# A Mamba layer with top-1 experts on one core: a ring of 16 token tiles, sliced output products, A folded into the exponential, a smaller tile table

### What does this kernel compute?

```python
xn = layernorm(x)                                    # (32, 512, 256)
# Mamba branch: DI = 512 channels, DS = 64 states
x_in, z = split(xn @ W_in.T); xc = silu(causal_conv4(x_in) + conv_b)
Bm, Cm, dt = split(xc @ W_x.T); dt = softplus(dt)     # 64, 64 and 1 per token
A = -exp(A_log)                                       # (64,)
h_t = exp(A * dt_t) * h_{t-1} + x_t * (B_t * dt_t)     # per channel and state
y_t = sum_s h_t[:, s] * C_t[s]
y = (y + xc * D) * silu(z); mamba = y @ W_out.T
# expert branch: 16384 tokens, 8 experts, one per token
e = argmax(xn @ gate_w + gate_b)
experts = xn @ expert_w[e] + expert_b[e]
return x + mamba + experts
```

### What was edited?

- Expert stage: the ring has 16 slots in place of 8, TensorE turns three tiles ahead through four PSUM banks and four copies, the loops on TensorE, VectorE, GpSimd and SyncE are written out, TensorE and VectorE read one table entry per tile (for the tile eight later) and SyncE still reads eight at once. The xs part of a slot is loaded again as soon as it is turned and its token numbers are copied; only the rs part waits for the scatter.
- The tile table is computed with tiles on partitions (128 x 2 values) in place of 136 values in a row, goes through DRAM into one row, and the zero block for the pads is filled by GpSimd.
- `product_out` is cut into six parts of four matmuls; one part follows each of the twelve exponents, and the last two products follow `rank`.
- The exponents are matmuls of dt (high and low part, repeated over the states), and A is the per-partition scale of the exponential. ScalarE widens the high part.
- The logits are turned by transposes in place of products with the identity.
- VectorE's `route_count` comes after `gate_y(n, 1, 3)` in place of before it; GpSimd's product B*dt*C has a tile of its own.

```diff
-TILE_RING = 8
+TILE_GROUP = 8
+TILE_RING = 16
+TURN_AHEAD = 3
...
-            with sp_eng.Fori(0, NT // TILE_RING - 1) as i:
-                row = of_tiles(mybir.EngineType.SP, i * TILE_RING + TILE_RING, NR - P)
-                for r in range(TILE_RING):
-
-                    sp_eng.wait_ge(out_sent[r], i * 16 + 16)
-                    load_xs(row[r], r)
-                    load_rs(row[r], r)
+            for first in range(TILE_RING, NT, TILE_GROUP):
+                row = of_tiles(mybir.EngineType.SP, 0, first, NR - P)
+                for t in range(first, first + TILE_GROUP):
+
+                    sp_eng.wait_ge(t_turned, t - TILE_RING + 1)
+                    sp_eng.wait_ge(t_tok, t - TILE_RING + 1)
+                    load_xs(row[t - first], t % TILE_RING)
+
+                    sp_eng.wait_ge(out_sent[t % TILE_RING], t // TILE_RING * 16)
+                    load_rs(row[t - first], t % TILE_RING)
...
             def turn_logits(m):
-                after(pe, stage_copied, m.count(STAGE, B_LOGIT + 2))
                 ps = stage.begin(m, STAGE, B_LGT)
+                pass_waits(pe, pe_passed)
                 for q in range(QB):
-                    ins = pe.matmul(ps[:, q * E:(q + 1) * E], lgt[:, q // KB, q % KB * P:(q % KB + 1) * P],
-                                    ident[0:E, 0:E], start=True, stop=True)
+                    ins = pe.transpose(ps[:, q * E:(q + 1) * E], lgt[:, q // KB, q % KB * P:(q % KB + 1) * P],
+                                       ident[0:E, 0:E])
...
-            def product_out(n, o):
+            def product_out(n, o, part):
...
+                terms = [(g, w, c) for c in range(CD) for g, w in ((hi, wout_hi), (lo, wout_hi), (hi, wout_lo))]
+                for k in range(part % 3 * CD, part % 3 * CD + CD):
+                    g, w, c = terms[k]
+                    ins = pe.matmul(ps[:, s * DM:(s + 1) * DM], g[:, c, :], w[:, c, :], start=(k == 0), stop=(k == 3 * CD - 1))
+                if part == 5:
+                    ins.then_inc(yout_full, 1)
...
                 for e in range(12):
                     if do_ab:
                         exponents(m, e)
-                    if do_cd and e % 4 == 3:
-                        product_out(n, e // 4)
+                    if do_cd:
+                        product_out(n, e // 6, e % 6)
                 if do_ab:
                     rank(m)
                 if do_cd:
-                    product_out(n, 3)
+                    for part in range(12):
+                        product_out(n, 2 + part // 6, part % 6)
...
+            for t in range(TURN_AHEAD):
+                turn_tile(t)
+            for t in range(NT):
+                if t + TURN_AHEAD < NT:
+
+                    turn_tile(t + TURN_AHEAD)
+                pe.wait_ge(t_copied, t + 1)
+
+                pe.wait_ge(t_sum, t + 1)
+                for k in range(KD):
+                    ins = pe.matmul(prod[t % 4][:, 0:DM], xt_t[t % 4][:, k * P:(k + 1) * P],
+                                    ew_sb[:, bass.ds(col[t % TILE_GROUP] + k * DM, DM)], start=(k == 0), stop=(k == KD - 1))
+                ins.then_inc(t_product, 1)
+                if t + TILE_GROUP < NT:
+                    col[t % TILE_GROUP] = tile_column(t + TILE_GROUP)
...
+                    act.activation(wide_hi[:, :, :], dt_hi[:, :].bitcast(F32).unsqueeze(2).to_broadcast([P, QB, DS]),
+                                   ACT.Copy).then_inc(wide_ready, 1)
...
-                               bank(m, B_EXP + e)[:, 0:t * P].rearrange("p (t n) -> p t n", n=P), ACT.Exp)
+                               bank(m, B_EXP + e)[:, 0:t * P].rearrange("p (t n) -> p t n", n=P), ACT.Exp,
+                               scale=a_col[:, 0:1])
...
-            for e in range(E):
-                ch.last()
-                ch.did(dve.scalar_tensor_tensor(e_j, tile_no, end[:, e:e + 1], e_j, ALU.is_ge, ALU.add))
-                ch.did(dve.tensor_scalar(t3, tile_no, end[:, e:e + 1], ntf[:, e:e + 1], ALU.is_ge, ALU.mult))
-                ch.last()
-                ch.did(dve.tensor_tensor(first, first, t3, ALU.add))
+            ch.did(dve.tensor_tensor(past, tile_p.unsqueeze(2).to_broadcast(wide), end.unsqueeze(1).to_broadcast(wide),
+                                     ALU.is_ge))
             ch.last()
+            ch.did(dve.tensor_tensor(steps, past, gap.unsqueeze(1).to_broadcast(wide), ALU.mult))
+            ch.did(dve.tensor_reduce(column, past[:, :, 0:E - 1], AX.X, ALU.add))
...
+            for t in range(NT):
+                r, got = t % TILE_RING, t // TILE_RING * 16 + 16
+                dve.wait_ge(xs_got[r], got)
+                dve.wait_ge(rs_got[r], got)
+                dve.tensor_copy(tok_i[r], xs_t[r][:, DM:XS_W]).then_inc(t_tok, 1)
+                dve.tensor_tensor(rs_t[r], rs_t[r], eb_sb[:, bass.ds(col[t % TILE_GROUP], DM)], ALU.add).then_inc(t_biased, 1)
+                if t + TILE_GROUP < NT:
+                    col[t % TILE_GROUP] = tile_bias(t + TILE_GROUP)
+                dve.wait_ge(t_biased, t + 1)
+                dve.wait_ge(t_product, t + 1)
+                dve.tensor_tensor(rs_t[r], prod[t % 4][:, 0:DM], rs_t[r], ALU.add).then_inc(t_sum, 1)
...
-            with pool.Fori(0, NT // TILE_RING) as i:
-                for r in range(TILE_RING):
-                    pool.wait_ge(t_tok, i * TILE_RING + (r + 1))
-                    pool.wait_ge(t_sum, i * TILE_RING + (r + 5))
-                    pass_waits(pool, pool_passed)
+            for t in range(NT):
+                r = t % TILE_RING
+                pool.wait_ge(t_sum, t + 5)
```

More of the change, by code:

```diff
@@ L129, in mamba_moe @@
     NT = T // P + E
-    assert NPAIR % 2 == 0 and NPAIR >= 6 and NT % TILE_RING == 0
+    assert NPAIR % 2 == 0 and NPAIR >= 6 and NT % TILE_GROUP == 0
     xs_dram = nc.dram_tensor("xs_dram", [NR, XS_W], F32, kind="Internal").ap()
     rs_dram = nc.dram_tensor("rs_dram", [NR, DM], F32, kind="Internal").ap()
+    tab_dram = nc.dram_tensor("tab_dram", [P, 6], I32, kind="Internal").ap()
     x_pair = x.rearrange("(n q p) d -> n p q d", p=P, q=QB)
@@ L167, in mamba_moe @@
         sp = [sb(f"sp{i}", [P, QB]) for i in range(8)]
-        dta = sb("dta", [P, QB, DS])
-        dta_hi, dta_lo = (sb(n, [P, QB, DS], F32R) for n in ("dta_hi", "dta_lo"))
+        bdtc = sb("bdtc", [P, QB, DS])
+        dt_hi = sb("dt_hi", [P, QB], F32R)
+        wide_hi, wide_lo = (sb(n, [P, QB, DS], F32R) for n in ("wide_hi", "wide_lo"))
+        a_col = sb("a_col", [P, 1])
         bdt = sb("bdt", [P, QB, DS])
@@ L219, in mamba_moe @@
         tok0 = [rows[:, 136:144], rows[:, 144:152]]
-        tile_no = rows[:, 152:152 + NT]
-        pad_row = rows[:, 152 + NT:160 + NT]
+        pad_row = rows[:, 152:160]
         gm_flat, fac_flat = (v[:, :, :].rearrange("p a n -> p (a n)") for v in (gm, fac))
@@ L243, in mamba_moe @@
         yout_full, yout_done, gated = map(sem, ("yout_full", "yout_done", "gated"))
-        softplus_step, exp_ready, dta_ready, split_ready = map(
-            sem, ("softplus_step", "exp_ready", "dta_ready", "split_ready"))
+        softplus_step, exp_ready, split_ready, wide_ready = map(
+            sem, ("softplus_step", "exp_ready", "split_ready", "wide_ready"))
         bdt_ready, bdtc_ready, diag_ready, kq_ready, kx_step = map(
@@ L251, in mamba_moe @@
         free_early = gz[0][:, :, :, :].rearrange("p a b n -> p (a b n)")
-        free_late = xc[1][:, :, :, :].rearrange("p a b n -> p (a b n)")
+        xt_flat = gm_flat
         ew_sb = xc[0][:, :, :, :].rearrange("p a b n -> p (a b n)")
         eb_sb = free_early[:, 0:E * DM]
[L255 to L259, removed]
+        tmp = free_early[:, E * DM:E * DM + 15 * E]
+        zero = free_early[:, E * DM + 15 * E:E * DM + 15 * E + XS_W]
+        xs_t = [xn[r // QB][:, r % QB, :] for r in range(TILE_RING)]
+        rs_t = [fac_flat[:, r * DM:(r + 1) * DM] for r in range(TILE_RING)]
+        xt_t = [xt_flat[:, r * DM:(r + 1) * DM] for r in range(4)]
         prod = yout_bank + level_bank
-        tok_i = [pos[0][:, r:r + 1] for r in range(TILE_RING)]
+        turned = proj_bank + stage_bank
+        tok_i = [pos[r // QB][:, r % QB:r % QB + 1] for r in range(TILE_RING)]
         signal = sb("signal", [1, 8])
         pad_i = sb("pad_i", [P, E], I32)
-        tile_i = sb("tile_i", [1, 3 * NT], I32)
+        tab = sb("tab", [P, 3, 2], I32)
+        tile_i = sb("tile_i", [1, P * 6], I32)
         cnt_i = sb("cnt_i", [P, E], I32)
@@ L276, in mamba_moe, with of_tiles, of_tile @@
             sem, ("t_turned", "t_copied", "t_product", "t_biased", "t_tok", "t_sum"))
-        def of_tiles(engine, first, most):
-            return nc.values_load_multi_w_load_instructions(tile_i[0:1, bass.ds(first, TILE_RING)], engines=[engine],
-                                                            min_val=0, max_val=most)[1]
+        def of_tiles(engine, entry, first, most, count=TILE_GROUP):
+            at = first % P * 6 + 2 * entry + first // P
```

(113 more changed lines are left out.)

28 lines of the change are left out of this document (9 added, 19 removed).

### What does the profiler show before the change?

One profiled execution on the slowest core, in us unless ns is written; L12 is line 12 of the kernel. 1 busy time (PEld: TensorE's weight loads), 2 busy tenths in 40 slices (PEclk: granted clock), 3 DMA queues, 4 the chain that ended last, 5 costly groups with the idle time before them and its releaser, 6 DMA issues. The chain is left out here.

```text
span 1784.8 us, 31537 instructions
## 1 busy us (share of the span) xinstructions
PE 1629.3 (91%) x9744; PEld 1285.5 (72%) x9745; DVE 1210.2 (68%) x2818; ACT 711.7 (40%) x1419; POOL 483.2 (27%) x483
## 2 busy tenths in 40 slices
PE   6799999999999999999999998999999996877776
PEld 5678787778777777778777877787878775666655
DVE  6767677767677676768586867676767665545544
ACT  4444444343544444444444444434343531222221
POOL 1302122121313131303040312112131307355665
PEclk9899999999999999999999999999999996988888
DMA  4000202020202020201111020202020205377775
GB/s 138 24 24 21 75 11 85 8 90 1 95 1 97 1 96 1 97 1 54 43 47 51 32 65 24 73 10 86 3 94 1 72 1 189 111 230 233 221 233 180
DMA packets 97501, 130.18 MB, mean 73 GB/s; under 512 B 12797, under 2 KB 83968, under 8 KB 97217
## 3 DMA queue, kind: packets, MB, share of 16 engines
q1 hardware_dynamic: 77664, 75.43, 14.1%
q0 software_dynamic: 19680, 52.79, 8.2%
HBM read 75.41 MB, written 53.81 MB: 72 GB/s over the span
## 5 line engine op out<-in xcount | busy, mean ns | idle before, releaser
L509 PE MATMUL yout<-gm,xct 128*128 128x512 f32 (+3 forms) x1024 | 285.1, 434 | 0.7 <-issue 0.7
L509 PEld LDWEIGHTS yout<-gm,xct 128*128 128x128 f32 x1024 | 180.9, 191 | 106.1 <-issue 63.2
L1121 POOL DMA_INDIRECT xs_dram<-xn,pos x128 | 126.6, 989 | 336.8 <-DVE pos L930 302.7
L790 DVE SCALAR_TENSOR_TENSOR xc<-proj,convs,xc 128x511 f32<-128x511 f32 (+2 forms) x192 | 143.8, 749 | 93.6 <-ACT xc L637 88.9
L790 DVE SCALAR_TENSOR_TENSOR xc<-yout,convs,xc 128x511 f32<-128x511 f32 (+2 forms) x192 | 143.7, 748 | 79.5 <-ACT xc L637 74.8
L1176 POOL DMA_INDIRECT out_x<-xc,pos x136 | 136.5, 1004 | 96.9 <-DVE pos L1092 57.0
L482 PEld LDWEIGHTS level<-fac 64*128 64x128 f32 x1792 | 114.4, 194 | 65.2 <-issue 65.2
L834 DVE SCALAR_TENSOR_TENSOR xc<-xc,convs,yout 128x512 f32<-128x512 f32 x128 | 95.6, 747 | 91.1 <-PE yout L509 88.4
L482 PE MATMUL level<-fac 64*128 64x64 f32 x1792 | 129.3, 285 | 24.9 <-DVE gm L822 24.9
L525 PE MATMUL yout<-wout_hi,gy_hi 128*128 128x256 f32 x512 | 149.9, 293 | 1.0 <-DVE res L850 0.9
L525 PE MATMUL yout<-wout_hi,gy_lo 128*128 128x256 f32 x512 | 148.1, 289 | 0.0
(11 more groups left out here) (176 smaller groups left out, 3575.2 us busy)
## 6 DMA issues: line engine op xcount, KB each, us to landing
xn<-xs_dram SPq DMA_DIRECT2D x136, 128.5 KB, 3.2
xc<-rs_dram SPq DMA_DIRECT2D x136, 128.0 KB, 3.2
xn<-in_x SPq DMA_DIRECT2D x16, 1024.0 KB, 7.8
res<-in_x SPq DMA_DIRECT2D x16, 1024.0 KB, 5.7
out_x<-xc,pos POOLq DMA_INDIRECT x136, 3.3
xs_dram<-xn,pos POOLq DMA_INDIRECT x128
rs_dram<-res,pos POOLq DMA_INDIRECT x128, 2.4
xc<-in_ew SPq DMA_DIRECT2D x1, 2048.0 KB, 18.7
```

Of the source, the lines that this page charges most:

```text
L509: ins = pe.matmul(ps[:, j * P:L], xct[:, j, c * P:(c + 1) * P], gm[:, ab, j * L:(j + 1) * L - j * P], start=(j == 0), stop=(j == KB - 1))
L790: ins = dve.scalar_tensor_tensor(out_c[:, s:L], unit_bank[u % 4][:, 0:L - s], convs[:, c, DC - 1 - s:DC - s], out_c[:, s:L], ALU.mult, ALU ...
L1121: pool.indirect_dma_start(dst, bass.IndirectOffsetOnAxis(ap=pos[pair.par][:, q:q + 1], axis=0), rows_sb[:, q, :], None).then_inc(sent, 16)
```

### What were the times without the change?

| quantity | before |
|---|---|
| time of the profiled execution | 1786.67 us |
| span in the profile | 1784.8 us |
| PE busy | 1629.3 us (91%) |
| DVE busy | 1210.2 us (68%) |
| ACT busy | 711.7 us (40%) |
| POOL busy | 483.2 us (27%) |
| PE busy from 300 to 500 us (pairs) | 191.93 of 200 us, granted clock 0.98 |
| PE busy from 1450 to 1500 us (last pair) | 32.39 of 50 us, granted clock 0.83 |
| PE busy from 1600 to 1650 us (expert tiles) | 38.76 of 50 us, granted clock 0.86 |
| DMA engines from 1600 to 1650 us | 0.76 busy, 237 GB/s |

### What did the forecast say?

Two stages were taken to bound the time: GpSimd's scatters in the expert stage, and the pairs, with TensorE 96% busy. The terms 43 + 18 + 3 + 8 = 72, of which 68 was taken, gave 1720 us, range 1695 to 1750.

### Did it help?

Run time went down by 2.1%.

The changed kernel took 1749.71 us (median of four runs, 1748.56 to 1750.81) beside 1788.3 us for the kernel before; the ratio is 0.9785 (95% interval 0.9773 to 0.9797). It is 38.6 us faster; the forecast was 68 us faster.

A forecast was written before the change was run, and what follows sets the result against it.

The forecast's parts named there:

- strongest way to a slower kernel: Tiles held at 1.75 us by SyncE's entries, DMA and code fetch, sliced products costing 0.5 us a pair: about 1795 us; slower 0.03.
- The stall at the group heads leaves GpSimd's path, 43 us: Expert stage: ring, earlier xs load and single entry reads take the stall off the path; 1.40 us a tile, 43 us less.
- The DMA engines as a limit: Expert stage: a close limit, 0.76 busy before the change and about full if the stage took 175 us.
- The ring: Expert stage: 16 slots, with earlier xs load and entries read tile by tile, remove the group-head stall; no size of its own.
- The sliced products fill TensorE's idle time, 15 to 20 us: Pairs: output product parts fill most of TensorE's 16.3 us per 1000 us idle before exponents; about 1.3 us a pair.
- The shorter logit turn, 3 us: Pairs: the shorter turn, 21.4 us of busy time before, mostly meets the wait for B*dt; some 3 us saved.
- The pairs, 21 us forecast: Pairs: the sliced products, 18 in the sum, and the shorter logit turn, 3, taken together.
- The table, 8 us: Before the last pair's masks: 24 VectorE operations of about 0.4 us shrink to a few small ones; 8 us less, on the path.

### Why was the prediction right in direction and too large?

The kernel is 38.6 us faster (1788.3 to 1749.7 us), where 68 us were forecast. The time lies 0.3 us inside the end of the stated range, 1695 to 1750 us, and two of the four runs lie beyond it: that it fell inside is luck. By the stages of the two profiles 14 pairs gave 18.7 us, the expert tiles 13.7 us and the last pair with the table 4.8 us. Two things carry the outcome. The largest part that a run isolates is A as scale of the exponential: with A put back on VectorE, and with it the tile that B*dt*C shared, the changed kernel took 1766.2 us, 16.5 us more. And the gain that the forecast put first, 43 us in the expert tiles, came to 13.7 us because SyncE's queue became the pace there: with its table reads left out the kernel took 1710.6 us, 39.1 us less. The forecast had named SyncE's batched entries, and output products that wait for their banks, as its strongest way to a slower kernel; both came about, at a smaller size. Its own sum held 0.11 us a tile for the queue and the DMA engines together, and nothing for the waiting products.

- **The stall at the group heads leaves GpSimd's path, 43 us: mechanism named, limit mis-sized.** The forecast took 1.40 us a tile, between GpSimd's 1.29 us per scatter and an unpriced allowance for SyncE and the DMA engines. It counted SyncE's loads (0.51 us each, 1.03 us a tile) and gave no number to its reading of eight entries. In the changed kernel SyncE starts the 16 loads of a group within 8.1 us and then stands 4.4 to 5.0 us between two starts, some 4 us more than the usual 0.54 us; with a further gap of about 1.5 us in some groups, whose cause is not shown, 13.2 us pass from group to group, 1.65 us a tile. The whole stage took 213.1 us between its first and last scatter, 1.58 us a tile. GpSimd's wait had the same size as before, 56.0 us beside 57.0, only behind another producer. The price could have been read in the trace of the kernel before, where SyncE's queue has a regular gap of 3.57 us at the head of its groups, counted there as part of waiting for scatters.
- **The DMA engines as a limit: near, but not the pace.** They were expected about full at 175 us. Without SyncE's reads they moved 298 GB/s at 0.93 busy, the stage took 176.6 us, and a scatter followed another by 1.31 us, close to the 1.29 us of GpSimd's own pace.
- **The ring: needed, and unpriced.** The forecast had one sum for ring, early xs load and entries read singly. With 8 slots and all else as changed the kernel took 1813.7 us, 64.0 us more: with 8 slots SyncE waits 66.9 us for scatters on top of its reads, with 16 it waits for none. Why this cost more than the 8 slots of the kernel before is open.
- **The sliced products fill TensorE's idle time, 15 to 20 us: the term failed.** TensorE's idle time before the exponents fell from 16.3 us in 1000 to nothing, and 22.3 us appeared before the output products. With the products whole again the kernel took 1746.3 us, no different within its interval. A product needs a bank that VectorE's addition of an earlier one frees; that addition stood behind 2.7 us of layer norm, so TensorE arrived early and waited some 2.0 us in each pair. In ten of 14 pairs the granted clock then stood at 0.50, the 1.2 GHz level, and the rest of the last product ran at 0.21 us a matmul instead of 0.12. From one pair's softplus to the next's, leaving aside the five that go from one turn of the loop to the next, pairs with this stretch took 92.1 us, pairs without it 90.6 us, and pairs of the kernel with whole products 91.0 us: slicing was worth 0.4 us a pair where the forecast had 1.3, and the slow clock took it back. With that addition ahead of the layer norm the kernel took 1738.4 us, 11.3 us less.
- **The shorter logit turn, 3 us: wrong sign.** It freed 1.3 us of TensorE time a pair, on an engine that then waited for VectorE. With products with the identity in its place the kernel took 1737.7 us, 12.0 us less. The turn itself is worth nothing either way: by the same measure pairs at full clock take 90.6 us with transposes and 90.5 to 90.6 us with products. What it moved is the stretch at half clock. With products only five of 14 pairs have one, and it falls among the exponents, ahead of a wait, where it costs 0.1 us; with transposes ten have one, and it falls on the last product, which the next pair waits for, where it costs 1.5 us. These are pairs of one execution each; no run changed the clock alone, and why some pairs have the stretch and others do not is open. The Trainium skill's page Perfetto Trace Analysis, in its section Transposes, advises making logical transposes as transposes and not as standard matmuls. The trace agrees for the engine (0.66 us in place of 1.95 for the eight blocks) and not for this kernel's time.
- **The pairs, 21 us forecast and 18.7 measured: close by luck, for another reason.** Neither of the two terms earned it. A as scale shortened VectorE's unbroken run between the softplus and the residual additions: from the end of the softplus to the next operation it needed 2.5 us before (multiply, round, subtract over 512 values) and 1.6 after (round 8 values, subtract). The forecast had not counted that run at all, because TensorE was 96% busy. By the same measure pairs at full clock took 91.8 us before (two pairs), 90.6 us in the changed kernel (four) and 91.8 us with A put back (one): 1.2 us a pair, by estimate about 17 us in 14 pairs. The averages over all pairs do not add up so simply: put back one at a time, A costs the 14 pairs 14.2 us, the logits as products save 11.0 us and whole products 2.1 us, about 1 us together where the change saved 18.7, and each edit also changes in how many of the 14 pairs the clock falls (ten in the changed kernel, five with the logits as products, two with whole products) and where. VectorE's routing count, which was moved too, was not put back by any run.
- **The table, 8 us: right on VectorE, half at the end.** VectorE's work on it fell from 11.9 us (1475.9 to 1487.8 us before) to 2.6 us (1456.1 to 1458.7 us after). From the last pair's first scatter to the first result scatter 4.8 us were saved. No run isolates where the rest went.

### What carries over to other kernels?

Price every queue that a loop leaves running at full pace, its register reads too: when a ring of buffers takes a wait off one engine, look at the engine that issues the loads next; here its reads cost 39 us. The section What "DMA-bound" means on the Trainium skill's page Perfetto Trace Analysis lists the issuing engine's sequencer as one of the limits and looks for a solid track of DMA slices. The trace has the issuing engine (SyncE) as the limit, but without a solid track: only 5.3 of 13.2 us of a group are slices, and the reads that set the pace lie between them. And before work is packed closer on the busiest engine, look which other engine frees its banks next, and in what order: here TensorE at 96% busy was led by VectorE, which was 72% busy but had no gap where it mattered. Where two kernels differ in how often the clock falls, compare pairs that ran at the same clock before giving the difference to an edit.

### What did the hardware show that was not expected?

Eight table reads into registers of SyncE held its queue about 4 us, half a microsecond each, and no load was issued meanwhile. In the changed kernel the granted clock fell to 0.50 for some 3 us in ten of 14 pairs, each time after a wait of TensorE of about 2 us, while in the other four the same wait was not followed by it. What the stretch costs depends on what TensorE runs meanwhile: 1.5 us a pair on the last product, which runs at 0.21 us a matmul instead of 0.12, and 0.1 us among the exponents.
